# First expert tile's products moved between the last exponentials, and a routing table built in eight blocks instead of three

### What is the reference?

```python
x = x + self_attn(layernorm(x))            # 16 heads of 16, rotary positions, softmax, output projection
x = x + cross_attn(ctx, ctx, layernorm(x)) # 16 heads, keys masked per batch row, softmax, output projection
x = x + ffn(layernorm(x))                  # 8 experts 256 -> 1024 -> 256, two per token

# ffn
router_logits = x @ router_w.T + router_b + 0.1 * expert_weights(lang_probs)
top_p, top_i = top_k(softmax(router_logits), 2); top_p = top_p / top_p.sum()
h = gelu(x @ w1[e] + b1[e]); y = h @ w2[e] + b2[e]
out = sum over the two experts of top_p * y
```

### Which lines change?

The first tile's row turn goes from slot 272 to 265, its two halves of the first layer from 277 and 280 to 266 and 270; ScalarE's GELUs for this tile become pieces of their own in the old slots 277 and 280. The eight filler matmuls ahead of the first row turn go with it. The table of the two-sided tiles is computed in slots 308 to 315 in eight blocks, with the same operations in a partly new order, instead of slots 308 to 310 in three.

```diff
-TILES_AT = ((258, "rows", 0), (259, "rows", 1), (260, "rows", 2), (261, "w1t", 0), (272, "xturn", 0),
-        (275, "xturn", 1), (276, "gelu_table", 0), (276, "meta", 0), (277, "up_a", 0), (277, "rows", 3),
-        (277, "meta", 1), (278, "w1t", 1), (279, "rows", 4), (280, "up_b", 0), (282, "up_a", 1), (283, "w1t", 2),
+TILES_AT = ((258, "rows", 0), (259, "rows", 1), (260, "rows", 2), (261, "w1t", 0), (265, "xturn", 0),
+        (266, "up_a", 0), (270, "up_b", 0), (275, "xturn", 1), (276, "gelu_table", 0), (276, "meta", 0),
+        (277, "gelu_a", 0), (277, "rows", 3), (277, "meta", 1), (278, "w1t", 1), (279, "rows", 4), (280, "gelu_b", 0), (282, "up_a", 1), (283, "w1t", 2),
...
-    for step in range(3):
+    for step in range(8):
         slots[STEADY_AT + 4 + step].pieces.append(("sides", CROSS, B - 1, step))
...
-            elif name in ("up_a", "up_b") and not mixed(n):
-                if name == "up_a":
+            elif name in ("up_a", "up_b", "gelu_a", "gelu_b") and not mixed(n) and (n > 0 or name[:2] != "up"):
+                if name[-1] == "a":
                     if n == 0:
                         act.wait_ge(m.s_b, 16)
                         act.wait_ge(m.s_values, len(ORDER) * H)
...
-                half = 0 if name == "up_a" else 1
+                half = "ab".index(name[-1])
                 act.wait_ge(m.s_up, 2 * n + 1 + half)
...
         if step == 0:
             chain.done(v.tensor_scalar(m.done[:, :], m.ends[:, :], float(FULL - EARLY), None, ALU.min))
+            chain.done(v.tensor_copy(m.rem[:, :], m.tiles_i[:, :]))
             then(v.tensor_tensor, m.ends[:, :], m.done[:, :], m.full[:, :], ALU.add)
+        elif step == 1:
             then(v.tensor_copy, m.done[:, 0:1], m.ends[:, 0:1])
             chain.done(v.tensor_tensor(m.done[:, 1:E], m.ends[:, 1:E], m.ends[:, 0:E - 1], ALU.subtract))
-            chain.done(v.tensor_copy(m.rem[:, :], m.tiles_i[:, :]))
             then(v.scalar_tensor_tensor, out=m.rem[:, :], in0=m.done[:, :], scalar=-float(P), in1=m.rem[:, :],
                  op0=ALU.mult, op1=ALU.add)
+        elif step == 2:
...
+        elif step == 3:
...
-        elif step == 1:
...
+        elif step == 4:
...
+        elif step == 5:
             then(v.tensor_tensor, skip, past,
                  m.gap[:, 0:E - 1].rearrange("p (a e) -> p a e", a=1).broadcast_to([P, many, E - 1]), ALU.mult)
+            chain.done(v.tensor_reduce(m.expert_f[:, known], past, AXX, ALU.add))
+        elif step == 6:
+            then(v.tensor_reduce, m.skipped[:, known], skip, AXX, ALU.add)
+            chain.done(v.tensor_copy(m.tile_expert[:, known], m.expert_f[:, known]))
...
         else:
```

More of the change, by code:

```diff
@@ L1431, in sides @@
             chain.done(v.tensor_scalar(m.done[:, :], m.ends[:, :], float(FULL - EARLY), None, ALU.min))
+            chain.done(v.tensor_copy(m.rem[:, :], m.tiles_i[:, :]))
             then(v.tensor_tensor, m.ends[:, :], m.done[:, :], m.full[:, :], ALU.add)
+        elif step == 1:
             then(v.tensor_copy, m.done[:, 0:1], m.ends[:, 0:1])
             chain.done(v.tensor_tensor(m.done[:, 1:E], m.ends[:, 1:E], m.ends[:, 0:E - 1], ALU.subtract))
-            chain.done(v.tensor_copy(m.rem[:, :], m.tiles_i[:, :]))
             then(v.scalar_tensor_tensor, out=m.rem[:, :], in0=m.done[:, :], scalar=-float(P), in1=m.rem[:, :],
                  op0=ALU.mult, op1=ALU.add)
+        elif step == 2:
             then(v.tensor_scalar, m.rem_i[:, :], m.rem[:, :], float(SIDE - 1), None, ALU.add)
+            chain.done(v.tensor_scalar(m.gap[:, :], m.done[:, :], -float(P), float(REGION), ALU.mult, ALU.add))
             then(v.tensor_scalar, m.sides_i[:, :], m.rem_i[:, :], SIDE.bit_length() - 1, None, ALU.logical_shift_right)
+        elif step == 3:
             then(v.tensor_copy, m.sides[:, :], m.sides_i[:, :])
-        elif step == 1:
             then(v.tensor_tensor, m.sums[:, :, :], m.upto[:, :, :],
                  m.sides[:, :].rearrange("p (a e) -> p a e", a=1).broadcast_to([P, E, E]), ALU.mult)
-            chain.done(v.tensor_scalar(m.gap[:, :], m.done[:, :], -float(P), float(REGION), ALU.mult, ALU.add))
+            chain.done(v.scalar_tensor_tensor(out=m.gap[:, :], in0=m.sides[:, :], scalar=-float(SIDE), in1=m.gap[:, :],
+                                              op0=ALU.mult, op1=ALU.add))
+        elif step == 4:
             then(v.tensor_reduce, m.ends[:, :], m.sums[:, :, :], AXX, ALU.add)
[L1446 to L1449, removed]
+            chain.done(v.scalar_tensor_tensor(out=m.gap[:, 0:E - 1], in0=m.done[:, 1:E], scalar=float(P),
+                                              in1=m.gap[:, 0:E - 1], op0=ALU.mult, op1=ALU.add))
             then(v.tensor_tensor, past,
@@ L1452, in sides @@
                  m.ends[:, 0:E - 1].rearrange("p (a e) -> p a e", a=1).broadcast_to([P, many, E - 1]), ALU.is_ge)
+        elif step == 5:
             then(v.tensor_tensor, skip, past,
                  m.gap[:, 0:E - 1].rearrange("p (a e) -> p a e", a=1).broadcast_to([P, many, E - 1]), ALU.mult)
-        else:
[L1456 to L1461, removed]
+            chain.done(v.tensor_reduce(m.expert_f[:, known], past, AXX, ALU.add))
+        elif step == 6:
+            then(v.tensor_reduce, m.skipped[:, known], skip, AXX, ALU.add)
+            chain.done(v.tensor_copy(m.tile_expert[:, known], m.expert_f[:, known]))
+            then(v.scalar_tensor_tensor, out=m.skipped[:, known], in0=m.done[:, 0:1].broadcast_to([P, many]),
+                 scalar=float(P), in1=m.skipped[:, known], op0=ALU.mult, op1=ALU.add)
+        else:
             then(v.scalar_tensor_tensor, out=m.skipped[:, known], in0=m.index[:, 0:many], scalar=float(SIDE),
```

### What did one profiled run look like?

One profiled execution on the slowest core, in us unless ns is written; L12 is line 12 of the kernel. 1 busy time (PEld: TensorE's weight loads), 2 busy tenths in 40 slices (PEclk: granted clock), 3 DMA queues, 4 the chain that ended last, 5 costly groups with the idle time before them and its releaser, 6 DMA issues.

```text
span 703.3 us, 16282 instructions
## 1 busy us (share of the span) xinstructions
PE 658.8 (94%) x5043; PEld 471.2 (67%) x5043; DVE 492.0 (70%) x1339; ACT 427.5 (61%) x789; POOL 274.1 (39%) x581
## 2 busy tenths in 40 slices
PE   8888999999999999999987999899899999999996
PEld 4555576666766657666654578798799954554795
DVE  1497787685876887868863434447877788999871
ACT  4444657567575688777544677566456545566751
POOL 4233335354234455544274153632232323332443
PEclk9999999999999999999999999999999999999999
DMA  5545445554555454775486461431122254445222
GB/s 137 142 118 158 129 135 158 153 150 133 144 155 167 139 167 133 211 203 145 139 311 237 150 214 40 128 72 32 32 43 37 42 128 92 105 102 99 41 28 30
DMA packets 55230, 87.52 MB, mean 124 GB/s; under 512 B 9822, under 2 KB 43498, under 8 KB 54122
## 3 DMA queue, kind: packets, MB, share of 16 engines
q1 hardware_dynamic: 45097, 74.23, 36.1%
q0 software_dynamic: 7600, 9.90, 8.6%
q10 hardware_dynamic: 2448, 2.36, 1.0%
HBM read 60.15 MB, written 25.97 MB: 122 GB/s over the span
## 4 chain that ended last, share of the span: by engine, by line
PE 53%; DVE 12%; issue 9%; DMA 8%; SPq 7%; POOL 5%; ACT 4%; another core or an unknown queue 1%; DVEq 1%; ACTq 0%; POOLq 0%
PE attention_psum L856 9%; PE attention_psum L863 8%; DMA out<-over,fc_sb 7%; PE attention_psum L848 7%; PE attention_psum L817 5%; PE attention_psum L798 4%; PE attention_psum L919 4%; PE attention_psum L742 4%; DVE over L1571 3%; PE attention_psum L753 3%; PE attention_psum L747 3%; SPq L646 3%; DVE neg_max L1474 2%; ACT weights L1094 1%; PE attention_psum L929 1%
## 5 line engine op out<-in xcount | busy, mean ns | idle before, releaser
L1474 DVE TENSOR_REDUCE neg_max<-attention_psum 128x2 f32<-128x512 f32 x256 | 165.3, 683 | 37.4 <-PE attention_psum L798 32.0
L1080 ACT ACTIVATE weights<-attention_psum 128x512 f32<-128x512 f32 x256 | 147.2, 594 | 69.6 <-PE attention_psum L817 52.8
L1571 DVE STREAM_TRANSPOSE over<-over 32x64 f32<-32x64 f32 x448 | 105.6, 236 | 6.1
L798 PE MATMUL attention_psum<-weights 99*128 99x256 bf16 x512 | 98.5, 274 | 9.3 <-DVE neg_max L1474 9.0
L817 PE MATMUL attention_psum<-weights 102*128 102x256 bf16 (+1 forms) x512 | 101.9, 273 | 4.7 <-ACT weights L1080 1.7
L1200 ACT ACTIVATE weights<-attention_psum,b_sb 128x128 f32<-128x128 f32 x200 | 57.0, 368 | 61.7 <-PE attention_psum L856 54.0
L856 PE MATMUL attention_psum<-over,v 128*128 128x128 f32 x736 | 88.0, 276 | 5.3 <-DVE over L1571 3.4
L856 PEld LDWEIGHTS attention_psum<-over,v 128*128 128x128 f32 x736 | 85.4, 192 | 8.9 <-DVE over L1571 5.3
L863 PE MATMUL attention_psum<-weights 128*128 x400 | 90.8, 380 | 0.2
L1823 POOL DMA_INDIRECT out<-over x25 | 39.3, 1574 | 112.9 <-DVE over L1588 104.3
L1832 POOL TENSOR_TENSOR weights<-weights 128x512 bf16<-128x512 f32 x32 | 37.0, 1158 | 115.3 <-ACT weights L1239 115.1
(11 more groups left out here) (220 smaller groups left out, 1135.2 us busy)
## 6 DMA issues: line engine op xcount, KB each, us to landing
parts<-weights SPq DMA_DIRECT2D x96, 128.0 KB
weights<-parts SPq DMA_DIRECT2D x64, 192.0 KB
weights<-parts SPq DMA_DIRECT2D x64, 128.0 KB
weights<-in_L_ffn_w SPq DMA_DIRECT2D x8, 1024.0 KB
loose<-in_L_ffn_b SPq DMA_DIRECT2D x22, 256.0 KB, 3.6
weights<-parts SPq DMA_DIRECT2D x64, 64.0 KB
w_sb<-in_L_ffn_w SPq DMA_DIRECT2D x8, 512.0 KB
weights<-in_L_ffn_w SPq DMA_DIRECT2D x8, 512.0 KB
```

The costliest lines, as they stand in the source:

```text
L798: last = pe.matmul(bank[:, t * S:(t + 1) * S], q[0:MAX0, h % HALF, t * P:(t + 1) * P], k[0:MAX0, h % HALF, :], start=True, stop=True)
L1080: act.activation(m.p[:, u % P_RING, :], m.b_bank[u % B_RING], ACT.Exp, scale=SCALE[ORDER[u // H][0]]).then_inc(m.b_free[u % B_RING], 1)
L1474: v.tensor_reduce(m.neg_max[:, :, h:h + 1], m.a_bank[u % A_RING].rearrange("p (t k) -> p t k", t=T), AXX, ALU.max, negate=True).then_inc(m ...
L1571: last = v.transpose(m.xT[n % 2][q:q + QUAD, :, r:r + QUAD], x[r:r + QUAD, :, q:q + QUAD])
```

### How fast was the old version?

| | us |
|---|---|
| median of 3 runs (lowest, highest) | 705.74 (704.43, 708.98) |
| profiled execution, its own time | 705.07 |
| its span | 703.3 |
| TensorE busy | 658.8 (94%) |
| VectorE busy | 492.0 (70%) |
| ScalarE busy | 427.5 (61%) |
| GpSimd busy | 274.1 (39%) |

### Faster or slower?

About level: a run takes 0.39% more time than it did.

The changed kernel took 707.88 us (median of 39 runs, 706.18 to 712.97), the kernel before 705.41 us in 39 runs beside it. The ratio is 1.0039, 95% interval 1.0026 to 1.0051: slower by 0.4%, some 2.7 us by the ratio (2.5 us between the medians), where 2.5 us less was forecast.

What follows compares the result with a forecast made beforehand. Handover bound by a chain through TensorE, ScalarE's exponentials and VectorE's routing, full tiles by TensorE's 7.02 us period. Handover: 2.0 us gained, some 2 us lost, about 0; table: 2.6 us gained. Predicted 703.2 us, range 700.8 to 706.0.

Steps and rivals of the forecast that it cites:

- table in eight blocks: Full tiles: the lumps' 5.4 us of VectorE, 0.67 us a tile, fit its 0.71 us slack; 2.6 us gained.
- Of 3.8 us of products perhaps 1.8 us fall into idle time: Handover, moved turn and products some ten slots up: part falls into TensorE's waits, leaving some 2 us lost earlier.
- 2.0 us gained before the GELUs: Handover: the first tile's sixteen products after the last values, 2.00 us on the chain, leave that place.
- The strongest way to a slower end: Handover: turn and products delay logits, choice and exponentials by their full 5.5 us; 704.9 us, or 707.5 without the table's gain.

### Why was the prediction wrong?

The forecast was 2.5 us less time. The changed kernel took 0.4% more, about 2.7 us. The main cause is the handover from attention to the experts: with that part of the change alone the kernel was 0.7% slower (ratio 1.0072, 710.81 us beside 706.83), with the table in eight blocks alone 0.24% faster (0.9976). Within the handover the largest piece is the first expert tile's 32 products, moved ahead of attention's end: they delay attention's last products by their full 3.76 us, of 3.94 us in all, and no idle time takes them up. The forecast's sum named both parts and missed four sizes. Here the last values are attention's last products of weights and values, behind which the first expert tile's GELUs can start; the moved work is that tile's row turn, its eight filler products and its two halves of 16 products. From the traces before and after:

| term | forecast, us | measured, us |
|---|---|---|
| moved work ahead of the last values | about +2.0 | +3.94 |
| gain between last values and GELUs | -2.0 | -0.62 |
| behind the GELUs, TensorE at half clock | not forecast | +1.62 |
| table in eight blocks | -2.6 | -1.50 |
| sum | -2.6 | +3.44 |

**"Of 3.8 us of products perhaps 1.8 us fall into idle time": wrong, none did.** This step failed first and by most: +2.0 us forecast, +3.94 us measured. The rows named for it showed 0.67 us of idle time, and the whole stretch from the logits to the last values had only 0.97 us before (TensorE busy for 11.93 of 12.90 us, 395.29 to 408.19), so 1.8 us was not there to be had. Nor was the 0.67 us usable: TensorE did wait that long for the choice of experts, but the choice hangs on the logits and on ScalarE, and both are fed by TensorE in program order. Work put ahead of them moves the whole chain, and the wait moves with it: 0.67 us before, 0.68 us after. With only the first half of the products early the last values came 1.88 us later than with none, with both halves 3.76 us later; each half took 1.88 us itself. Two other readings fall. The early turn with its eight fillers is not the cause: with the turn alone early the handover was 0.2 us longer. And a place behind the routing's count is no better than one ahead of it: with the second half put there ScalarE's next exponentials wait 1.91 us for TensorE's scores.

**"2.0 us gained before the GELUs": the products do leave that place, but ScalarE has its own line there.** Between the last values and the GELUs ScalarE loads the GELU table (1.28 us) and copies the head sums (0.57 us). Before, this ran under TensorE's products, and ScalarE was idle for only 0.41 us ahead of the GELUs, so most of the 2.0 us could not be gained; after, it is the bound, and the GELUs start 2.57 us behind the start of the last values in place of 3.19.

**The gap that the second half left was not in the sum.** That half ran while TensorE waited for ScalarE, off the chain, so I counted its removal as nothing. It was part of what kept TensorE busy there: 4.38 us of the six from 412 to 418 us before, 1.45 us after. The granted clock then fell from 1.00 to 0.50, the next work on the chain, the turn of batch row 6, took 1.60 us for 1.06, and 16 products 2.89 us for 1.79. With 20 filler products in that gap the clock stayed at 1.00, both were back (1.09 and 1.79 us), and the handover was 1.63 us shorter. With the second half back in the gap the clock stayed up as well. So the clock's part is shown; the kernel with the handover's part alone, profiled, paid somewhat more, 1.94 us for the turn.

**The table: right in its direction and mechanism, 2.6 us forecast and 1.50 us measured.** Twelve tile periods went from 87.98 to 86.48 us, and to 86.46 to 86.48 us in each of the four other kernels whose table is in eight blocks. The forecast divided VectorE's 5.4 us by eight tiles and compared 0.67 us with a slack of 0.71 us, as if the slack were VectorE's alone. But VectorE's copy of the next weights waits for TensorE's products, too (0.94 us in one period). Where the turned rows came late, TensorE's 32 products took 3.84 us on the chain in place of 3.57, and the period was 7.40 to 7.47 us in place of 7.02. With a margin of less than 0.05 us, five of the first nine periods were long.

**The strongest way to a slower end** that was named: turn and products delay the chain by their full 5.5 us, less 1.7 us of fillers no longer behind, 2.0 us gained before the GELUs and nothing from the table, 707.5 us. Its first step held: 3.8 us net, 3.94 us measured. That the total came near is luck: it took 2.0 us for a gain of 0.62 us and nothing for the table's 1.50 us, and left out the clock's 1.62 us.

What rests on argument: that the 1.29 us copies, longer than 1.10 us, come from both engines working at the same time; no run took this apart. Each kernel's trace is of one execution, so where a stretch was not changed differences between kernels may be scatter.

### What carries over to other kernels?

An engine's wait inside a dependent chain is not free room if the link that it waits for hangs on the same engine's earlier work: what is put ahead delays that link too, and the wait moves along. First add up the idle time that is there at all. Put the moved work where the engine waits for somebody who needs nothing more from it. Before taking work out of such a wait, ask what the engine will do instead; off the chain it may still be what keeps TensorE's clock up. And when a bound is removed, read the runner-up's own line (here a table load and a copy) before counting the whole of it as gain.

### What did the runs show of the hardware?

In the changed kernel two idle spells of TensorE, 1.74 and 2.88 us with 1.06 us of products between them, were followed by the granted clock at 0.50; with only the handover's part of the change, 1.88 and 2.89 us, it fell as well. With the second half of the products back, 1.92 and 1.42 us of idle time and 24 products between them, it stayed at 1.00, and before the change, with 1.62 us, too. I had not expected so small a rearrangement to reach it.

TensorE stopped in front of single products with issue as the releaser in the profile, that is, with nothing named that it waited for (0.46, 0.45 and 1.03 us near 455 us before). Every kernel but the one with 20 fillers more has such stops there, 1.7 to 2.6 us together; in that one the stretch around them is 2.4 us shorter than in the changed kernel. No run shows what they are.
